# SBUF addresses of matmul operands moved, in a fused attention and mixture-of-experts layer

**Profiler page.** One profiled execution on the slowest core, in us unless ns is written; L12 is line 12 of the kernel. 1 busy time (PEld: TensorE's weight loads), 2 busy tenths in 40 slices (PEclk: granted clock), 3 DMA queues, 4 the chain that ended last, 5 costly groups with the idle time before them and its releaser, 6 DMA issues.

```text
span 1890.5 us, 53361 instructions
## 1 busy us (share of the span) xinstructions
PE 1844.1 (98%) x20422; PEld 1675.4 (89%) x20422; DVE 1399.4 (74%) x4092; ACT 1228.5 (65%) x3354; POOL 1003.3 (53%) x1506
## 2 busy tenths in 40 slices
PE   5899999999999999999999999999999999999998
PEld 2489899999999998999999999999999999998987
DVE  7688887777777776666766776676676788788886
ACT  4566666666676666666666666666666666666664
POOL 0144437786767763343343333433442767776774
PEclk9999999999999999999999999999999999999999
DMA  9645302434343422445455445446443132323222
GB/s 262 217 169 187 133 23 69 148 101 149 116 143 111 148 72 96 140 158 184 146 163 177 153 153 195 147 147 194 155 145 105 57 114 87 107 89 102 88 75 65
DMA packets 158603, 249.91 MB, mean 132 GB/s; under 512 B 27280, under 2 KB 112528, under 8 KB 158352
## 3 DMA queue, kind: packets, MB, share of 16 engines
q1 hardware_dynamic: 134688, 150.79, 24.2%
q0 software_dynamic: 23664, 95.70, 15.8%
HBM read 151.54 MB, written 94.90 MB: 130 GB/s over the span
## 4 chain that ended last, share of the span: by engine, by line
PE 93%; DMA 1%; DVE 0%; ACT 0%; POOL 0%; issue 0%; SPq 0%; POOLq 0%; DVEq 0%
PE d_bank L696 19%; PE d_bank L748 15%; PE d_bank L734 13%; PE d_bank L723 12%; PE d_bank L709 9%; PE d_bank L764 9%; PE d_bank L822 6%; PE d_bank L809 3%; PE d_bank L780 2%; PE d_bank L832 2%; DMA d_x<-queued_rows 1%; PE d_bank L769 1%; PE d_bank L791 1%; POOL d_probs L1351 0%; ACT d_probs L893 0%
## 5 line engine op out<-in xcount | busy, mean ns | idle before, releaser
L1351 POOL TENSOR_SCALAR d_probs<-d_probs,d_inverse 128x512 f32<-128x512 f32 (+3 forms) x1024 | 551.2, 553 | 689.6 <-DVE d_inverse L1028 689.3
L893 ACT ACTIVATE d_probs<-d_probs,d_bias 128x512 f32<-128x512 f32 (+3 forms) x1024 | 562.7, 552 | 154.2 <-DVE d_bias L1022 154.2
L1022 DVE CUSTOM_DVE_ANT_0 d_probs<-d_bank,mask 128x512 f32<-128x512 f32 (+3 forms) x1024 | 430.0, 485 | 1.5 <-PE d_bank L734 1.4
L696 PE MATMUL d_bank<-d_xnt,wqk_all 128*128 128x512 f32 x1536 | 404.4, 399 | 0.6 <-PEq L146 0.6
L696 PEld LDWEIGHTS d_bank<-d_xnt,wqk_all 128*128 128x128 f32 x1536 | 271.1, 188 | 51.2 <-issue 0.7
L748 PE MATMUL d_bank<-d_probs_t,d_v 128*64 128x128 f32 x5120 | 307.8, 275 | 0.1
L748 PEld LDWEIGHTS d_bank<-d_probs_t,d_v 128*64 128x64 f32 x5120 | 276.9, 137 | 16.8 <-issue 5.0
L734 PE MATMUL d_bank<-d_ks,d_qs 64*128 64x512 f32 (+3 forms) x3072 | 273.3, 323 | 4.7 <-issue 3.0
L734 PEld LDWEIGHTS d_bank<-d_ks,d_qs 64*128 64x128 f32 x3072 | 241.0, 186 | 21.0 <-issue 4.5
L723 PEld LDWEIGHTS d_bank<-ident_r,d_probs_moved 64*128 64x128 f32 x5120 | 221.0, 135 | 26.0 <-issue 26.0
L723 PE MATMUL d_bank<-ident_r,d_probs_moved 64*128 64x64 f32 x5120 | 235.4, 245 | 3.6 <-POOL d_probs L1351 3.5
(11 more groups left out here) (126 smaller groups left out, 2162.9 us busy)
## 6 DMA issues: line engine op xcount, KB each, us to landing
queued_rows<-d_zeros SPq DMA_DIRECT2D x79, 256.0 KB, 2.4
d_x<-queued_rows SPq DMA_DIRECT2D x79, 256.0 KB, 3.9
routed_rows<-d_y SPq DMA_DIRECT2D x79, 256.0 KB, 2.8
expert_rows<-d_w SPq DMA_DIRECT2D x32, 384.0 KB, 3.1
a_x_in<-in_L_attn_x SPq DMA_DIRECT2D x16, 512.0 KB, 8.3
xn_rows<-a_xn SPq DMA_DIRECT2D x16, 512.0 KB, 4.9
d_normal<-xn_rows SPq DMA_DIRECT2D x32, 256.0 KB, 3.3
d_base<-in_L_attn_x SPq DMA_DIRECT2D x32, 256.0 KB
```

The lines of the kernel that those rows point to most:

```text
L696: last = pe.matmul(to[:, :], wqk[:, n % PAIRS, "qk".index(kind), wa, k, :], xnt[n // PAIRS % 2][:, xb, k, :], start=first, stop=(k == KD - ...
L893: act.activation(part, part, ACT.Exp, bias=bias[:, i, h:h + 1], scale=-1.0, accum_out=total[which][:, at % 4:at % 4 + 1]).then_inc(exp_don ...
L1022: dve.tensor_tensor_reduce(out=probs[:, i, h, 0:cols], in0=bank(f"s{fill}", u, h)[:, at * P:at * P + cols], in1=mask[:, T - cols:T], scale ...
L1351: pool.tensor_scalar(part, part, inverse[which][:, at % 4:at % 4 + 1], 1.0, ALU.mult, ALU.mult).then_inc(norm_done, 1)
```

**Old kernel.**

- median of 3 runs: 1892.37 us
- lowest and highest run: 1892.1 and 1893.67 us
- span of the profiled execution: 1890.5 us
- TensorE matmul, busy: 1844.1 us, 20422 instructions
- TensorE weight load, busy: 1675.4 us
- VectorE, busy: 1399.4 us
- ScalarE, busy: 1228.5 us
- GpSimd, busy: 1003.3 us

**Computes.**

```python
xn = _layernorm(x, axis=-1)
# attention
wei = einsum('bhqk,bhsk->bhqs', xn @ Wq, xn @ Wk) * 64 ** -0.5
wei = softmax(where(causal, wei, -inf))
attn = concat_heads(wei @ (xn @ Wv)) @ Wo + bo
# feed-forward
logits = sigmoid(xn @ gate_w + gate_b)
values, idx = top_k(logits, k=2); values = values / sum(values)
routed = sum(values * expert_mlp[idx](xn))      # silu(x @ wg) * (x @ wu) @ wd
return x + attn + (xn + shared_mlp(xn) + routed)
```

**Modification.** The tensors are the same, and so are the instructions. The order in which `program` allocates the tensors that are kept changes, and `skip_to` puts unused bytes ahead of some, so that the next one begins at a given place (`phase`) modulo 256 bytes. `hs` is allocated earlier. The expert region begins at 196224 in place of 196576; inside it `slot_h...` tensors are moved by a further 128 bytes and those from 32 lines on by 64.

```diff
-FLEX_AT = 229344 - 32 * 1024
+LINE = 256
+FLEX_AT = (229344 - 32 * 1024 - 192) // LINE * LINE - 128

+def skip_to(nc, stack, name, phase):
+
+    past = (phase - (nc.sbuf_base + 31) // 32 * 32) % LINE
+    if past:
+        stack.enter_context(nc.sbuf_tensor("skip_" + name, [P, past // 4], F32))

         out_t = [[sb(f"out_t{r}{hl}", [P, GROUP, T], F32R) for hl in range(HALVES)] for r in range(2)]
+        skip_to(nc, ctx, "hs", 64)
+        hs = sb("hs", [P, HALVES, T], F32R)
...
-        hs = sb("hs", [P, HALVES, T], F32R)
         def flex(name, shape, dt, at):

-            return nc.alloc_sbuf_tensor_at("d_" + name, shape, dt, offset=FLEX_AT + at * 256)
+            shift = 128 if name.startswith("slot_h") else 64 if at >= 32 else 0
+            return nc.alloc_sbuf_tensor_at("d_" + name, shape, dt, offset=FLEX_AT + at * 256 + shift)
...
-                                               offset=FLEX_AT + 125 * 256 + 64 * n)
+                                               offset=FLEX_AT + 125 * 256 + 64 + 64 * n)
...
-        keep = {
-            "ident_r": sb("ident_r", [P, P], F32R),
-            "mask": sb("mask", [P, T]),
-            "wqk": sb("wqk_all", [P, PAIRS, 2, HALVES, KD, P], F32R),
-            "wv": sb("wv_all", [P, HALVES, KD, H * DK], F32R),
-            "wo": sb("wo_all", [P, HALVES, PAIRS, D], F32R),
-            "shared": sb("shared_all", [P, HALVES, WROW], F32R),
-            "weight": [sb(f"weight{n}", [P, TT]) for n in range(2)],
-            "slot": [sb(f"slot{n}", [P, TT], I32) for n in range(2)],
-            "weight_row": sb("weight_row", [P, SLOT_TILES], I32),
-        }
+        keep = {"weight_row": sb("weight_row", [P, SLOT_TILES], I32)}
+        skip_to(nc, ctx, "xnt", 192)
         keep["xnt"] = [sb(f"d_xnt{r}", [P, HALVES, KD, T], F32R) for r in range(2)]
         keep["probs_at"] = nc.sbuf_base
         keep["probs"] = sb("d_probs", [P, QT, 2, T])
...
+        keep["ident_r"] = sb("ident_r", [P, P], F32R)
+        keep["mask"] = sb("mask", [P, T])
+        keep["weight"] = [sb(f"weight{n}", [P, TT]) for n in range(2)]
+        keep["slot"] = [sb(f"slot{n}", [P, TT], I32) for n in range(2)]
+        skip_to(nc, ctx, "wqk", 0)
+        keep["wqk"] = sb("wqk_all", [P, PAIRS, 2, HALVES, KD, P], F32R)
+        keep["shared"] = sb("shared_all", [P, HALVES, WROW], F32R)
+        skip_to(nc, ctx, "wv", 128)
+        keep["wv"] = sb("wv_all", [P, HALVES, KD, H * DK], F32R)
+        keep["wo"] = sb("wo_all", [P, HALVES, PAIRS, D], F32R)
+        skip_to(nc, ctx, "rest", 192)
```

**After the run.** About level: a run takes 0.47% more time than it did.

The changed kernel takes 1900.09 us (median of 4 runs, 1899.46 to 1904.19), the kernel before 1892.23 us beside it (1889.62 to 1893.67). The ratio is 1.0047, with a 95% interval of 1.0032 to 1.0062: slower by some 8 us. The profiled execution of the changed kernel is the longest of the four: 1904.19 us, with a span of 1902.5 us. That of the kernel before had 1890.5 us.

The account below looks back on a forecast made before the run. TensorE, busy 98% of the span, was taken as the bound. Savings of 15.8 us at 5 ns per matmul would give 1876.6 us; with 2 to 3 us lost on transposes, about 1879 us, range 1860 to 1898 us.

Parts of the forecast that it names:

- What bounds the kernel: TensorE, busy 98% of the span at full granted clock; anything saved or added on a matmul arrives at the end.
- The saving on q and k: Query and key projections (L696), weights from 64 bytes short to 64 past: 5 ns off each of 1536 matmuls, 7.7 us.
- The two 512-column products with the shared weights: Shared-weight products against xnt (L780), weights from 64 bytes short to 64 past: 1.0 us saved.
- The experts: Routed experts' products (L822, L809), operands from level to 64 bytes past: 4.7 and 2.4 us saved.
- The v and output projections: L709 and L764, already 64 bytes past before the change and still so after; no term in the sum.
- The transposes: 5120 transposes (L723), operand from 64 bytes past the identity to level: 2 to 3 us lost, partly hidden.
- The strongest way to the other side: Every L723 transpose pays 5 ns, costing 25.6 us; kernel ends at about 1902 us; chance of slower overall 0.16.

**Why the prediction was wrong.**

**The main cause.** The change moves the weights of the q and k projections, the stationary operand of these matmuls, from 64 bytes short of the moving operand, modulo 256, to 64 bytes past it. There the 512-column matmuls have a median of 397 in place of 392 ns and are busy 4.9 us longer, and the v projection between them is busy 2.3 us longer. With the q, k and shared weights of the changed kernel alone put back to 64 short, and every other tensor at the same address, the time fell from 1900.09 to 1891.1 us. With the q and k weights of the kernel before alone put to 64 past, and what lies behind them moved by 256 bytes, it rose from 1892.12 to 1900.47 us, as much as the whole change; the move by 256 bytes alone gave 1894.87 us.

**What bounds the kernel** was said rightly: TensorE was busy 98% of the span in both, and its matmuls' busy time grew, by 15.5 us, while the other engines' stood still.

**The saving on q and k** is the step that failed. The prediction took 5 ns per matmul off 1536 matmuls, 7.7 us, because 256-column matmuls took 277 and 280 ns at 64 past and 283 ns level. Nothing in the trace had compared 64 short with 64 past, nor any two distances for 512-column matmuls of this kind; the text itself said that the best of these matmuls was unknown, and still gave them the largest term. It came out with the other sign: q and k were busy 409.3 us after 404.4 us. With the weights level they took 402.8 us, so that level, the slower of the two places tried for the experts, was the best of four for q and k. The two 512-column products with the shared weights, forecast to gain 1.0 us, went the same way (49.8 after 49.3 us, a median of 394 after 392 ns); they reached 394 ns also where only the q and k weights were moved, so their own distance is not shown to be the cause.

**The experts** were foreseen with the right sign: 4.7 and 2.4 us forecast, 1.7 and 0.7 us measured in the changed kernel. With their region alone moved, the kernel took 1887.4 us, 4.7 us less than before, and their gate and up products gained 3.8 us busy (122.7 after 126.5 us).

**The v and output projections** were left out of the sum, since their distance stays. v was busy 2.3 us longer. With the q and k weights alone moved in the kernel before, v went from a median of 277 to 281 ns; with everything behind the mask, the q and k weights included, shifted by 256 bytes and no distance changed, it stayed at 277 ns. In the kernel with the q and k weights alone moved, v took 277 ns on average where expert products precede the projections, as before, and 281 ns in place of 279 where they do not. So a row of v's own distance cannot forecast its pace: that changes with the place of another group's weights and with what else runs in the unit. Of the 1.4 us by which the output projection was busy longer, 1.3 belong to the clock: 12 of its matmuls near the end took 2.93 us in place of 1.65 us, at a granted clock of 0.50 in place of 1.00, and 2.93 us also in the kernel that was only shifted by 256 bytes. Away from both ends it was busy 133.2 ns a matmul in both kernels, before and after the change.

**The transposes** were forecast to lose 2 to 3 us, as their operand goes from 64 past the identity to level; they were busy 2.3 us longer (237.7 after 235.4 us). The kernels that keep 64 past there stayed near before (235.5 us with the q and k weights alone moved), and the one with only the q, k and shared weights put back kept the loss (237.2 us). Some 0.4 us of it arose at the lower clock near the end, where 16 transposes took 1.21 us in place of 0.84 us. No run moved the identity alone.

**The strongest way to the other side** named 1902 us, 2 us from what was measured, but by another way: the transposes were to lose 25.6 us. They lost a tenth of that. The time was near for a wrong reason.

The measured 1900.09 us lies above the range of 1860 to 1898 us, and the chance of 0.64 for faster rested almost half on the term with the wrong sign (7.7 of 15.8 us).

The Trainium skill, "TensorE: Matmul & The Clock Gate", in Part 2 under "Step-by-step: what each phase is for", states: "Loading the next tile's weights doesn't steal SBUF read bandwidth from the running matmul." No run here measures these reads by themselves. But the place of the weights is not free in these runs: with the same instructions, the median of the q and k matmuls goes from 390 to 397 ns when the q, k and shared weights alone are moved from level to 64 past.

What stays open: why the place of the weights acts at all, how it reaches the v projection, and the 2.8 us that a shift by 256 bytes cost by the medians. In every kernel here the moving operand of q and k begins at 192 modulo 256 and v's weights at 128. So the runs do not separate the distance of the q and k weights to their moving operand from their distance to v's weights, nor from their own place modulo 256, which is 0 in both kernels that take 1900 us.

**What to carry to other kernels.**

On a kernel whose TensorE is full, a few nanoseconds per matmul, set by where the operands lie, are worth 5 to 8 us in 1900; try such a placement one operand pair at a time and keep the pairs that pay, as the expert region did here (4.7 us) and the q and k weights did not (8 us lost). A distance that is good for one shape is no forecast for another shape, and none for the distances that the trace has never seen. Before a microsecond or two of a group's busy time is put down to an address, compare a stretch with the same granted clock in both profiles: of the output projection's 1.4 us here, 1.3 were the clock's. Before an effect measured on one group of matmuls is multiplied by the count of another, look for a row of that shape at that distance; if there is none, the term has no sign.

**What the runs showed of the hardware that was not expected.**

- The 512-column matmuls of q and k took a median of 390 ns with the weights level modulo 256, 392 ns at 64 short and at 128 past, and 397 ns at 64 past; the 256-column expert products took 283 ns level and 278 to 281 ns at 64 past. Level was the best place for the one group and the slower of two for the other.
- Matmuls whose own operands stay where they are can change their pace: v had a median of 281 or 276 ns in two kernels that differ in nothing but the place of the q, k and shared weights.
- The granted clock fell near the end of the changed kernel's profiled execution and not of that of the kernel before: 12 output matmuls took 2.93 us at 0.50 (1.2 GHz) and 1.65 us at 1.00 (2.4 GHz), each soon after a wait of 1.80 us for GpSimd.
- The Trainium skill, "TensorE: Matmul & The Clock Gate", section "Wait — 56ns, not 53.3ns?", gives 215.7 ns from start to start for back-to-back matmuls of 512 columns once the clock is up. Here, at a granted clock of 1.00, the steps are longer: with a weight load ahead of every matmul, six of q or k took 1.37 us at best in the lines shown, 228 ns each, and 1.40 us, 233 ns each, at 64 past.
